# Three of four groups of the cross attention's maxima among the last FF tiles

**Trace summary.** One profiled execution on the slowest core, in us unless ns is written; L12 is line 12 of the kernel. 1 busy time (PEld: TensorE's weight loads), 2 busy tenths in 40 slices (PEclk: granted clock), 3 DMA queues, 4 the chain that ended last, 5 costly groups with the idle time before them and its releaser, 6 DMA issues.

```text
span 726.1 us, 17256 instructions; the slowest of 8 cores (717.5 to 726.1 us)
## 1 busy us (share of the span) xinstructions
PE 623.2 (86%) x5874; PEld 450.9 (62%) x5874; DVE 448.3 (62%) x968; ACT 314.8 (43%) x469; POOL 182.2 (25%) x188
## 2 busy tenths in 40 slices
PE   5779875697579998999899989998999789887897
PEld 5558542454345776577567756775678458764686
DVE  3853777557757785687577857775776655322411
ACT  0233234454556236633663366336623853234232
POOL 4026004302322312232113111312132322130321
PEclk9955796788769999999999999999999999777878
DMA  8940021114012201220131113100410020001000
GB/s 243 311 141 1 6 71 53 33 22 93 33 51 69 62 28 43 72 58 29 43 87 43 30 42 88 43 29 25 95 36 28 25 56 9 29 11 25 18 2 18
DMA packets 36900, 40.00 MB, mean 55 GB/s; under 512 B 10840, under 2 KB 31872, under 8 KB 36304
## 3 DMA queue, kind: packets, MB, share of 16 engines
q1 hardware_dynamic: 34416, 29.24, 15.5%
q10 hardware_dynamic: 2400, 9.67, 4.1%
HBM read 16.50 MB, written 2.62 MB: 26 GB/s over the span
## 4 chain that ended last, share of the span: by engine, by line
PE 67%; DVE 15%; issue 8%; ACT 4%; DMA 3%; SPq 1%; POOL 1%; DVEq 1%; ACTq 0%; POOLq 0%
PE ps L1093 36%; PE ps L1314 8%; PE ps L1223 5%; PE ps L1069 3%; PE ps L1144 3%; PE ps L1235 3%; DVE m_q L1845 3%; PE ps L1086 3%; PE ps L1195 2%; ACT probs L838 2%; PE ps L1025 2%; PE ps L1184 1%; DMA probs<-in_q 1%; PE ps L1165 1%; DVE o_c L1877 1%
## 5 line engine op out<-in xcount | busy, mean ns | idle before, releaser
L1093 PE MATMUL ps<-ah,w 128*128 128x256 f16 x960 | 164.1, 285 | 3.8 <-DVE ah L1770 2.3
L608 POOL TENSOR_TENSOR ff_l<-ff_g,ff_h 128x256 fp32r<-128x256 f32 x80 | 58.5, 732 | 268.1 <-ACT ff_h L874 264.9
L1845 DVE TENSOR_REDUCE m_q<-ps 128x4 f32<-128x1024 f32 x80 | 96.1, 1219 | 35.9 <-PE ps L1144 35.4
L1093 PEld LDWEIGHTS ps<-ah,w 128*128 128x128 f16 x960 | 97.8, 102 | 28.4 <-issue 12.4
L838 ACT ACTIVATE probs<-ps,sc 128x1024 f32<-128x1024 f32 x80 | 85.8, 1111 | 45.0 <-PE ps L1184 44.8
L1093 PE MATMUL ps<-al,w 128*128 128x256 f16 x320 | 91.4, 285 | 0.0
L864 ACT ACTIVATE ff_g<-ps,cvec,sc 128x256 f32<-128x256 f32 x80 | 45.1, 564 | 100.5 <-PE ps L1093 94.8
L1896 DVE SCALAR_TENSOR_TENSOR ff_g<-ps,cvec,ff_g 128x256 f32<-128x256 f32 x80 | 38.6, 482 | 77.3 <-ACT ff_g L864 74.7
L874 ACT ACTIVATE ff_h<-ff_g 128x256 fp32r<-128x256 f32 x80 | 33.3, 416 | 92.4 <-DVE ff_g L1896 91.6
L1314 PE MATMUL ps<-w_h,ff_h 128*128 128x320 f32 x160 | 56.9, 356 | 8.4 <-POOL ff_l L608 8.4
L847 ACT ACTIVATE probs<-ps,sc 77x1024 f32<-77x1024 f32 x40 | 44.4, 1110 | 22.8 <-PE ps L1195 22.7
(11 more groups left out here) (185 smaller groups left out, 1266.2 us busy)
## 6 DMA issues: line engine op xcount, KB each, us to landing
w<-in_w ACTq DMA_DIRECT2D x3, 1152.0 KB, 24.0
o_c<-o_raw SPq DMA_DIRECT2D x16, 192.0 KB, 3.6
x_in<-in_x SPq DMA_DIRECT2D x8, 320.0 KB, 3.2
xb<-in_x SPq DMA_DIRECT2D x8, 320.0 KB, 2.9
out<-late SPq DMA_DIRECT2D x8, 320.0 KB, 2.2
q<-qk_h SPq DMA_DIRECT2D x16, 128.0 KB, 2.6
o_c<-o_raw SPq DMA_DIRECT2D x16, 128.0 KB, 3.6
q<-q_h SPq DMA_DIRECT2D x16, 128.0 KB, 2.1
```

Of the source, the lines that this page charges most:

```text
L608: nc.gpsimd.tensor_tensor(ff_l[:, m % 2], ff_g[:, m % 2], ff_h[:, m % 2].bitcast(f32), ALU.subtract).then_inc(ffl_done.sem, 1)
L1093: last = mm(dst, lhs, rhs, start=(n == 0), stop=(n == len(pairs) - 1))
L1845: V.tensor_reduce(m_q[0][:, :, n, :], flat[s].rearrange("p (g k) -> p g k", k=N), AX.X, ALU.max, negate=True).then_inc(max_red.sem, 1)
```

**Starting point.**

| | before |
|---|---|
| time, median of 2 | 723.39 us (720.76 to 726.01) |
| profiled execution, its own time | 727.68 us |
| span of its slowest core | 726.1 us |
| spans of its cores | 717.5 to 726.1 us |
| PE busy | 623.2 us (86%) |
| DVE busy | 448.3 us (62%) |
| ACT busy | 314.8 us (43%) |
| POOL busy | 182.2 us (25%) |
| PE in the chain that ended last | 67% of the span |

**Reference program.**

```python
def _attn(x, ctx, wq, wk, wv, wo, bo, heads):
    ...
    sim = jnp.einsum('bhid,bhjd->bhij', q, k) * scale
    a = jax.nn.softmax(sim, axis=-1)
    out = jnp.einsum('bhij,bhjd->bhid', a, v)
    ...
    return out @ wo + bo
h1 = _ln(x, n1_g, n1_b)
x = _attn(h1, h1, q1, k1, v1, o1_w, o1_b, heads) + x
h2 = _ln(x, n2_g, n2_b)
x = _attn(h2, context, q2, k2, v2, o2_w, o2_b, heads) + x
h3 = _ln(x, n3_g, n3_b)
proj = h3 @ ff_w1 + ff_b1
a, g = jnp.split(proj, 2, axis=-1)
ff = a * jax.nn.gelu(g, approximate=False) @ ff_w2 + ff_b2
return ff + x
```

**Change tried.**

- Cross maxima are computed in four whole groups (`p` 0 to 3), both halves of a group together, each half in its own bank, instead of in eight halves.
- From step 2 on, groups 0, 1 and 2 of the next step's cross attention are computed at the end of the step before: group 0 after FF tile 8, groups 1 and 2 between the two products of FF tile 9. They use the slots of `ring`. On VectorE their reductions stand in the same order, groups 1 and 2 ahead of `output`. Only group 3 stays inside, behind the second self score, in banks 6 and 7.
- The turn of the cross maxima moves from T = 7 to T = 3, and the projection blocks from T = 7, 8 and g = 1, 2, 3 to T = 2, 4, 6, 8 and g = 1. Step 1 computes all four groups of sample 0 inside and has the projection blocks where they were.
- The first score of the next sample now takes slot 0.
- In the tail step one group is left; the cross scores start behind FF tile 1 instead of 3, and everything behind them moves forward by two tiles. The last normalisation and its transposes stand ahead of the tail's last FF product and last FF sum.

```diff
-        MAX2_AT = {2: (0, 1), 3: (2, 3), 4: (4,), 5: (5,), 6: (6, 7)}
-        MT2_AT, RECIPROCAL_AT = 7, 4
-        QK_SELF, QK_CROSS = {7: 0, 8: 1}, {1: 2, 2: 3, 3: 4}
+        CROSS_OUTSIDE, RECIPROCAL_AT = 3, 4
+        def cross_inside(i):
+            return {2: 0, 3: 1, 4: 2, 5: 3} if i == 1 else {1: CROSS_OUTSIDE}
+        def mt2_at(i):
+            return 7 if i == 1 else 3
...
-        TAIL_MAX2 = {0: (0, 1), 1: (2, 3, 4, 5), 2: (6, 7)}
-        TAIL_FIRST, TAIL_REC, TAIL_PROJ = 4, 7, 9
-        TAIL_BESIDE = {0: 4, 2: 5}
-        def qk_at(on):
-            return (QK_SELF, QK_CROSS) if CROSS in on else (QK_FIRST, {})
+        TAIL_FIRST, TAIL_REC, TAIL_PROJ = 2, 5, 7
+        TAIL_BESIDE = {0: 2, 2: 3}
+        def qk_at(i):
+            if i < 1:
+                return QK_FIRST, {}
+            return ({7: 0, 8: 1}, {1: 2, 2: 3, 3: 4}) if i == 1 else ({2: 0, 4: 1, 6: 2, 8: 3}, {1: 4})
...
-                    units += [(("st", 0), QKV, exp_done[0], 1, 1)]
-            return units
+                    units += cross_maxima_of(0, 1)
+            return units + cross_maxima_of(1, CROSS_OUTSIDE) + first_score
...
-            def maxima2(u, e, on, banks):
-                (T0, nt), h = MAX2_PAIRS[u // 2], u % 2
+            def maxima2(p, e, dst):
+                T0, nt = MAX2_PAIRS[p]
...
+                        for h in range(2):
+                            last = mm(dst[h][:, c:c + J], q42[64 * h:64 * h + 63, T, q * P:(q + 1) * P],
+                                      k42[64 * h:64 * h + 63, T, :], start=True, stop=True)
                 last.then_inc(max2_done.sem, 1)
+            def maxima2_inside(p, e, on):
+                if p in (0, CROSS_OUTSIDE):
+                    pe.wait_ge(out_ready.sem, out_ready.at(e - 2))
+                    pe.wait_ge(qk_lo.sem, qk_lo.at(e + 1))
+                if p > 0:
+                    pe.wait_ge(max2_red.sem, max2_red.at(e, p))
+                maxima2(p, e, ps_f2)
...
                 def tile(m):
                     if FFN in on:
                         ff1(m, i - 2, bank_of)
+                    if m == NM - 1 and SELF in on:
+                        for p in range(1, CROSS_OUTSIDE):
+                            maxima2(p, i, banks_of(take(tab, ("max2", p), i)))
                     if FFN in on and m > 1:
                         ff2(m - 2, i - 2, on)
...
+                    if m == TR2_AT and SELF in on:
+                        maxima2(0, i, banks_of(take(tab, ("max2", 0), i)))
...
                 for m in range(TAIL_PROJ, NM):
                     tile(m)
-                for m in (NM - 2, NM - 1):
-                    ff2(m, i - 2, on)
+                ff2(NM - 2, i - 2, on)
                 transposes(2, i - 1, flat[take(tab, ("late", 2), i)])
+                ff2(NM - 1, i - 2, on)
...
-            def reduce2(u, e, banks):
+            def reduce2(p, e, banks):
...
+                for h in range(2):
+                    last = V.tensor_reduce(m_q[1][:, h, T0:T0 + nt, :].rearrange("p t q -> p (t q)"),
+                                           banks[h][:, 0:nt * KT * J].rearrange("p (g k) -> p g k", k=J),
+                                           AX.X, ALU.max, negate=True)
+                last.then_inc(max2_red.sem, 1)
...
+                    if m == TR2_AT and SELF in on:
+                        reduce2(0, i, banks_of(tab["max2", 0][0]))
+                if SELF in on:
+                    for p in range(1, CROSS_OUTSIDE):
+                        reduce2(p, i, banks_of(tab["max2", p][0]))
                 if FFN in on:
                     output(i - 2)
...
                 for m in range(TAIL_PROJ, NM - 1):
                     ff_product(m, i - 2)
+                normalise(2, i - 1, i, "late")
                 ff_product(NM - 1, i - 2)
-                normalise(2, i - 1, i, "late")
+                tr_lo_part(2, i - 1, flat[tab["late", 2][0]])
                 output(i - 2)
-                tr_lo_part(2, i - 1, flat[tab["late", 2][0]])
```

More of the change, by code:

```diff
@@ L173, in xattn_block @@
         max_done, max_red = Event("max_done", NT), Event("max_red", NT)
-        max2_done, max2_red = Event("max2_done", 8), Event("max2_red", 8)
+        max2_done, max2_red = Event("max2_done", 4), Event("max2_red", 4)
         mt_done = [Event(f"mt_done{a}", 1) for a in range(2)]
@@ L225, in tail @@
             return CROSS in on and SELF not in on
-        TAIL_MAX2 = {0: (0, 1), 1: (2, 3, 4, 5), 2: (6, 7)}
-        TAIL_FIRST, TAIL_REC, TAIL_PROJ = 4, 7, 9
-        TAIL_BESIDE = {0: 4, 2: 5}
-        def qk_at(on):
-            return (QK_SELF, QK_CROSS) if CROSS in on else (QK_FIRST, {})
+        TAIL_FIRST, TAIL_REC, TAIL_PROJ = 2, 5, 7
[4 more added lines that the diff above has]
+            return ({7: 0, 8: 1}, {1: 2, 2: 3, 3: 4}) if i == 1 else ({2: 0, 4: 1, 6: 2, 8: 3}, {1: 4})
         def units_of(on):
             if tail(on):
-                units = [(("max2", 0), CROSS, mt_row[1], 1)]
+                units = [(("max2", CROSS_OUTSIDE), CROSS, max2_red, CROSS_OUTSIDE + 1), (("mt2", 0), CROSS, mt_row[1], 1)]
                 for g in range(NG):
@@ L247, in maxima_of, with cross_maxima_of @@
                 return [(("max", n), QKV, max_red, n + 1) for n in range(a, b)]
-            scores = [(("st", T), SELF, exp_done[0], T + 1) for T in range(1, NT)]
-            next_step = [(("mt", 0), QKV, mt_row[0], 1, 1), (("v", 0), QKV, v_copied, KT, 0), (("st", 0), QKV, exp_done[0], 1, 1)]
+            def cross_maxima_of(a, b, *at):
+                return [(("max2", p), SELF, max2_red, p + 1, *at) for p in range(a, b)]
+            scores = [(("st", 1), SELF, exp_done[0], 2, 1)]
+            scores += [(("st", T), SELF, exp_done[0], T + 1) for T in range(2, NT)]
+            turned = [(("mt", 0), QKV, mt_row[0], 1, 0), (("v", 0), QKV, v_copied, KT, 1)]
+            first_score = [(("st", 0), QKV, exp_done[0], 1, 0)]
+            next_step = turned + first_score
             if FFN not in on and SELF not in on:
@@ L258, in units_of @@
                         + [(("kv2", 0), SELF, v2_copied, 1), (("rb", 0), SELF, o_norm[0], 1)]
-                        + maxima_of(0, 1) + [(("rb", 1), CROSS, o_norm[1], 1)] + maxima_of(1, NT) + next_step)
+                        + maxima_of(0, 1) + [(("rb", 1), CROSS, o_norm[1], 1)] + maxima_of(1, NT) + turned
+                        + cross_maxima_of(0, 2) + cross_maxima_of(2, CROSS_OUTSIDE, 1) + first_score)
             def max_units(key):
@@ L285, in units_of, with banks_of @@
                         units += [(("late", 2), CROSS, tr_lo[2], 1)]
-                    units += [(("st", 0), QKV, exp_done[0], 1, 1)]
-            return units
+                    units += cross_maxima_of(0, 1)
+            return units + cross_maxima_of(1, CROSS_OUTSIDE) + first_score
         TW = 8
         MAX2_PAIRS = [(0, 3), (3, 3), (6, 3), (9, 1)]
+        def banks_of(s):
+            return [slot[s][:, h, :] for h in range(2)]
         def ring(active, before, units_of=units_of, slots=2):
@@ L879, in exps @@
                 for T in range(NT):
-                    if T == MT2_AT and CROSS in on:
+                    if T == mt2_at(i) and CROSS in on:
                         max_row(1, i - 1, ps_f2[1])
@@ L989, in tile @@
                     ff_hi(m, i - 2)
-                for m in range(TAIL_FIRST):
-                    if m == TAIL_FIRST - 1:
-                        max_row(1, i - 1, slot[tab["max2", 0][0]][:, 1, :])
+                tile(0)
+                max_row(1, i - 1, flat[tab["mt2", 0][0]])
+                for m in range(1, TAIL_FIRST):
                     tile(m)
@@ L1147, in maxima1 @@
                 last.then_inc(max_done.sem, 1)
-            def maxima2(u, e, on, banks):
-                (T0, nt), h = MAX2_PAIRS[u // 2], u % 2
[L1153 to L1157, removed]
+            def maxima2(p, e, dst):
+                T0, nt = MAX2_PAIRS[p]
+                if p == 0:
                     pe.wait_ge(q2_spread.sem, q2_spread.at(e))
                     pe.wait_ge(k2_spread.sem, k2_spread.at(e))
-                if u >= 2:
-                    pe.wait_ge(max2_red.sem, max2_red.at(e, u - 1))
                 for T in range(T0, T0 + nt):
@@ L1164, in maxima2 @@
                         c = ((T - T0) * KT + q) * J
-                        last = mm(banks[h][:, c:c + J], q42[64 * h:64 * h + 63, T, q * P:(q + 1) * P],
-                                  k42[64 * h:64 * h + 63, T, :], start=True, stop=True)
+                        for h in range(2):
+                            last = mm(dst[h][:, c:c + J], q42[64 * h:64 * h + 63, T, q * P:(q + 1) * P],
+                                      k42[64 * h:64 * h + 63, T, :], start=True, stop=True)
                 last.then_inc(max2_done.sem, 1)
+            def maxima2_inside(p, e, on):
[5 more added lines that the diff above has]
+                maxima2(p, e, ps_f2)
             def max_turn(a, e, dst):
@@ L1323, in attention @@
```

(48 more changed lines are left out.)

**Estimate beforehand.** TensorE was taken to bound the steady steps, losing time mainly at the seam between steps. The terms 7 + 5 - 3 + 2 gave 11 us, of which 10 were kept: 713 us, likely between 704 and 722.

**After the run.** The kernel now needs 1.9% more time.

The kernel after takes 738.56 us (median of 11 runs, 736.0 to 788.26) against 724.22 us before (10 runs): ratio 1.0193, 95% interval 1.0161 to 1.0225. Some executions are slow whatever the kernel; they are left out of the ratios, but counted in the medians. The profiled execution of the kernel after took 740.0 us, its span on the slowest core, core 0, is 738.5 us.

A forecast was written before the change was run, and what follows sets the result against it.

The forecast's parts named there:

- the strongest way to the other side: Seam between steps: reductions are the longer chain, output and first score slip over 1.5 us a step, time stays 724 us.
- Projection blocks in new places may wait for their own copies: Moved projection blocks: possible waits for their copies, the reason to keep 10 us of the 11 us sum.
- Waits of TensorE for the cross reductions go, 7 us with six steps.: Seam between steps: TensorE's 6.0 us of waits over five steps go almost whole, about 7 us with six steps.
- Two moved groups fill a wait of 0.86 us, +5 us, less 3 us for the reductions.: Last FF tile: two groups fill the low-part wait, 5 us gained; reductions ahead of the next first score cost 3 us.
- The wait for the output stays.: Seam: TensorE's wait for the output, 3.0 us over five steps, stays, as the remaining group stands behind the second score.
- The tail gives 2 us.: Tail step: part of the last FF phase's 2.3 us wait for its normalised input is hidden, about 2 us.

**Why the prediction was wrong.**

The forecast was 713 us, and the kernel took 738.6 us; even the strongest way to the other side that I named ended at 724 us.

The main cause of the slowdown is the new place of the projection blocks: four of the five now stand in the self scores and only one in the cross part, where three stood before. With these blocks alone put back to their old places the kernel took 725.0 us, 13.6 us less. They cost time mainly through TensorE's clock. In the cross part the engine has too little left to do, stands still for 0.9 us ahead of the last cross scores, and is then granted 1.2 GHz for 3.4 us, in 25 of the 32 steady attention parts of the eight cores. With 16 products a step added in the pauses, which nobody reads, the kernel took 723.9 us, 14.6 us less. With 7 of the 16, in the cross part alone, it took 728.3 us.

All eight cores of the profiled executions, steps 3 to 6, which makes 32 attention parts for each kernel. The first column is the time at 1.2 GHz of each core from 240 to 540 us, the others count the stretches at 1.2 GHz by where they begin:

| kernel | us at 1.2 GHz | first 6 us of an attention part | last 6 us, behind the cross scores |
|---|---|---|---|
| before | 3.4 on seven cores, 13.7 on one | 10 | 0 |
| after | 17.0 to 30.3 | 21 | 25 |
| 9 and 7 products added | 0 on all eight | 0 | 0 |
| 7 products added in the cross part | 3.4 to 10.2 | 15 | 0 |
| blocks put back | 3.4 to 10.2 | 12 | 0 |
| blocks put back, the last group of maxima one score later | 10.2 to 13.7 | 26 | 0 |
| VectorE's order in the third step put back | 10.2 to 21.7 | 27 | 15 |
| blocks and order put back | 0 to 6.8 | 11 | 0 |

The stretches behind the cross scores come with the blocks' new place and go with either remedy. In the kernel after, the one attention part of the 32 without a stretch at 1.2 GHz is 26.2 us long, the 16 with one are 27.3 to 27.6 us, and the 15 with two are 28.4 to 28.8 us, so each stretch costs about 1.2 us there.

Point by point:

- "Projection blocks in new places may wait for their own copies", for which I kept back 1 us of the sum. This is the step that failed. Putting the blocks back is worth 13.6 us, and the price is of another kind than a wait for a copy: I did not ask what TensorE would have left to do in each stretch once the blocks were gone from it. A smaller share of it is a longer path: at full clock the attention parts are 26.2 us long with the blocks in their new places, and 25.4 to 25.8 us with the blocks put back.
- "Waits of TensorE for the cross reductions go, 7 us with six steps." The waits went as forecast, from 6.0 to 0.8 us for the maxima, with 1.4 us come back ahead of the first scores. The time didn't follow, even with the blocks put back and at full clock: the attention part is then about 1 us shorter than before, but TensorE still stands still for 2.5 us in it, against 2.2 us before, and the 1 us is that of the 36 products which now stand in the FF part. A removed wait was counted as time, but another wait took its place, for the output and for exponentials.
- "Two moved groups fill a wait of 0.86 us, +5 us, less 3 us for the reductions." The wait for the last FF product's low part was filled and is gone from the steady steps but for 0.4 us at one seam. But the three groups of products also stand there, and the FF parts grew by 0.65 to 1.5 us a step, 5.2 us in all on core 5. The term was mis-sized: 2 us of gain, measured 5 us of loss. I had called the products moved, and then counted only the pause that they fill. With blocks and VectorE's order put back, core 5's five attention parts sum up to 136.95 us, 4.2 us less than before, and its FF parts to 224.95 us, 3.5 us more: the loss uses up most of the gain.
- "The wait for the output stays." It grew, from 0.6 to 1.1 us a step, since it now comes one self score earlier.
- "The tail gives 2 us." It did in size. On core 5 the stretch behind step 6 is 3.2 us shorter (148.8 against 152.0 us), of which 1.3 us lie in step 7's attention part. The wait of 2.3 us for the normalised input is down to 0.6 us, but the cross scores of the tail wait 3.3 us for the row of maxima, against 1.5 us before on this core; the rest of the gain was not taken apart.
- Not seen at all: in the third step VectorE's six cross reductions stand ahead of the normalisation that the next transposes need. With that order alone put back the kernel took 733.2 us, 5.3 us less.
- The named rival was that output and first score slip by over 1.5 us a step and the time stays the same. In the step from 435.0 us on of core 5 the first score did come about 1.4 us later against the turn ahead of it than before, and the output 0.6 us. This is not what made the kernel slower: with the blocks put back and the reductions left at the seam, the time was that of the kernel before.

What stays open: how much of the 14.6 us is the clock's. With both groups of products added, four attention parts take 103.7 us on the mean of the eight cores, against 111.7 us after the change; 46 stretches on eight cores at about 1.2 us each give 6.9 of these 8.0 us, by my estimate. The pause alone does not decide it: in step 7, which has no projection blocks, the kernel after waits for the same 0.9 us, and on none of the eight cores is there a stretch at 1.2 GHz in the last 6 us of that attention part. No run held the clock fixed and moved the blocks, and why the stretches in the first 6 us of an attention part also became more frequent (10, then 21) was not isolated. One execution's profile of each kernel stands behind the clock figures. The kernel after was not run again beside the experiments.

**What to carry to other kernels.**

Before work is moved out of a stretch, or forward from a thin one to a dense one, list what the main engine will have left in each stretch: in this kernel the independent products beside the chain of scores, exponentials and values were no burden there, but what kept TensorE from pausing. A wait that is removed counts as time only if no other wait takes its place; compare how long the engine stands still in the stretch, before and after. Read the granted clock stretch by stretch, together with the number of products: fewer products in more time was the mark of it here. Where a pause can't be avoided, a few products into a bank that is overwritten anyway are a quick test; here they also undid the whole loss.

**What the runs showed of the hardware.**

I had not expected pauses this short to matter. In the kernel after no wait of TensorE in a steady attention part of core 5 is longer than 1.2 us, and in the 8.4 us ahead of a fall of the clock the engine was busy for 7.24 us. Each such fall lasted 3.4 us and made the attention part about 1.2 us longer. In about the same place, with unread products added, it was busy for 8.20 us at a clock of 1.00, and no fall came. Stretch of core 5 in the run with 9 and 7 products added:

```profile
374.30:382.70 8.40, 8.20 (x100) 4.17 (x97) 6.99 (x15) 6.07 (x7) 2.82 (x2) 1.00 0.33 58
```

The same pause did not always bring a fall: in step 7 of the kernel after, TensorE waits 0.9 us ahead of the last cross scores too, and on none of the eight cores does a fall begin in the last 6 us of that attention part.

Nor had I expected that a kernel gets 14.6 us faster by 16 useless products in each of its steady steps.
